# Graph attention layer on one core: a plain store at the tail, Newton tiles in PSUM, and the last group's h in pieces

## What was changed

The tail: the last block's x + h is loaded back from its copy into `out_tail` during the last steps, VectorE (three tiles of four in each half) and ScalarE with GpSimd (the fourth) add the scaled result to it, and SyncE stores it with a plain DMA; each half is turned as soon as its own two banks are copied out. The Newton step: `rs0` and `mean_sum` lie in PSUM, and the order of its multiplications differs. The last group: TensorE first makes the two columns of s1 and s2 for its four tiles, then h in pieces of one matmul each between the turns of the maximum and of r; VectorE takes the h in two halves, one after the factors, one after the first mask; GpSimd makes the low part of that group's node in two halves after steps 15 and 23 of the first block, where it made it before step 0.

```diff
+        with nc.sbuf_tensor("early_p_lo", [P, LS, IB], F32) as early_p_lo:
+            pass
...
-        nrm = sb("nrm", [P, 5, G], F32)
-        mean_sum = sb("mean_sum", [P, 2, G], F32)
+        nrm = sb("nrm", [P, 4, G], F32)
...
+        last_node_t = [early_p_lo[:, LS - 1, 0:2 * F], early_p_lo[:, LS - 1, 2 * F:4 * F]]
+        last_s = psum[:, 0, 2 * P:2 * P + 2 * G].rearrange("p (k o) -> p k o", o=2)
...
-        mean_diff, squares, square_diff, rs0, newton = (nrm[:, n, :] for n in range(5))
+        mean_diff, squares, square_diff = (nrm[:, n, :] for n in range(3))
+        newton = nrm[:, 3, :]
+        rs0 = psum[:, 2, 0:G]
+        mean_sum = psum[:, 2, G:3 * G].rearrange("p (s k) -> p s k", k=G)
...
+            sp.wait_ge(p_lo_ready, NB * T + 2 - U)
+            sp.wait_ge(sum_done, NB * T + 2 - U)
+            sp.dma_start(out_tail, xh_dram[:, bass.ts(NB - 1, TB), :]).then_inc(tail_loaded, 16)
+
+            for half in range(2):
+                tiles = slice(half * TB // 2, (half + 1) * TB // 2)
+                sp.wait_ge(scaled, (NB - 1) * TB + (half + 1) * 3)
+                sp.wait_ge(tail_added, half + 1)
+                sp.dma_start(out_t[:, (NB - 1) * TB + tiles.start:(NB - 1) * TB + tiles.stop, :],
+                             out_tail[:, tiles, :]).then_inc(tail_stored, 16)
...
-            pool.wait_ge(factors_ready, 3)
-            low_node(NG - 1, XS - 1)
...
+                if first:
+                    for half in range(2):
+                        for k in range(U):
+                            low(b * T + (half + 1) * U + k, k)
+                        low_of_last_group(half, last=(half == 1))
+                with pool.Fori(3 if first else 1, Q) as q:
...
-                pool.dma_start(out_t[:, (NB - 1) * TB + tiles.start:(NB - 1) * TB + tiles.stop, :],
-                               out_tail[:, tiles, :], accum_op=ALU.add).then_inc(acc_stored, 16)
...
+                nc.gpsimd.tensor_tensor(out_tail[:, half * TB // 2, :], out_tail[:, half * TB // 2, :],
+                                        scaled_tail[:, half, :], ALU.add).then_inc(tail_added, 1)
...
-                    nc.vector.scalar_tensor_tensor(out=newton, in0=rs0, scalar=-0.5, in1=rs0, op0=ALU.mult,
-                                                   op1=ALU.mult).then_inc(newton_done, 1)
+                    nc.vector.scalar_tensor_tensor(out=newton, in0=rs0, scalar=-0.5, in1=var_eps[:, s % 2, :],
+                                                   op0=ALU.mult, op1=ALU.mult).then_inc(newton_done, 1)
...
-                    nc.vector.tensor_tensor(newton, newton, var_eps[:, s % 2, :], ALU.mult).then_inc(newton_done, 1)
+                    nc.vector.tensor_tensor(newton, newton, rs0, ALU.mult).then_inc(newton_done, 1)
...
+            dve.wait_ge(last_s_ready, 1)
+            nc.vector.tensor_copy(s_cols[:, T - G:T, :], last_s).then_inc(s_ready, 1)
+            dve.wait_ge(s_ready, (NG - 1) * PG + 1)
+            nc.vector.tensor_reduce(s2_max[:, 0:1], s2, AX_X, ALU.max).then_inc(s2_max_ready, 1)
...
+            take_last_h(0)
             dve.wait_ge(factors_ready, 3)
...
                     nc.vector.tensor_copy(r_buf[:, 0, columns], psum[:, S0 + half, :]).then_inc(r_copied, 1)
+                take_last_h(1)
...
+            for k in range(G):
+                if k % PG == 0:
+                    pe.wait_ge(node_t_ready, (NG - 1) * PG + k // PG + 1)
+                for kf in range(KF):
+                    last = last_part(k, slice(F, FD), last_s[:, k, :], kf)
+            last.then_inc(last_s_ready, 1)
+            last_h(0, 0)
             pe.wait_ge(s2_max_ready, 1)
...
+            last_h(0, 1)
+            last_h(1, 0)
             pe.wait_ge(exps_ready, 1)
             nc.tensor.transpose(psum[0:T, 0, 0:P], r_cols, ident[:, :]).then_inc(r_ready, 1)
+            last_h(1, 1)
...
+            for k in range(PG, G):
+                for kf in range(KF):
+                    last_h(k, kf)
```

More of the change, by code:

```diff
@@ L117, in gat_layer @@
         weights2, exps = row_max, gate
+        scaled_tail = r_buf[:, :, 0:F]
         xh_rows = ring_f[:, 6:8, :].rearrange("p s (k f) -> p (s k) f", f=F)
@@ L142, in gat_layer @@
         s_ready = sem("s_ready")
+        last_s_ready = sem("last_s_ready")
+        last_h_ready = sem("last_h_ready")
         h_used = sem("h_used")
@@ L169, in gat_layer @@
         scaled = sem("scaled")
-        odd_scaled = sem("odd_scaled")
+        tail_loaded = sem("tail_loaded")
+        tail_drained = sem("tail_drained")
+        tail_scaled = sem("tail_scaled")
+        tail_added = sem("tail_added")
+        tail_stored = sem("tail_stored")
         acc_stored = sem("acc_stored")
@@ L280, in _ @@
             block_of_rows(NB - 1, 0, last=True)
+            sp.wait_ge(p_lo_ready, NB * T + 2 - U)
[7 more added lines that the diff above has]
+                             out_tail[:, tiles, :]).then_inc(tail_stored, 16)
+            sp.wait_ge(tail_stored, 32)
             sp.wait_ge(second_pass_ready, 1)
             with sp.If(sp.value_load(second_pass[0:1, 0:1]) > 0):
-                sp.wait_ge(acc_stored, 16 * (NB + 2))
+                sp.wait_ge(acc_stored, 16 * NB)
                 sp.dma_start(s1_dram.rearrange("t p -> p t"), s1, allow_slow_non_contiguous=True)\
@@ L328, in _, with low_of_last_group @@
             pool.dma_start(r_dram, r_turned).then_inc(acc_stored, 16)
-            pool.wait_ge(factors_ready, 3)
-            low_node(NG - 1, XS - 1)
+            def low_of_last_group(half, last):
+                if half == 0:
+                    pool.wait_ge(hi_ready, NG)
+                    pool.wait_ge(h_used, 2 + NG * PG)
+                pair = slice(half * PG, (half + 1) * PG)
+                tiles = slice((NG - 1) * G + half * PG, (NG - 1) * G + (half + 1) * PG)
+                done = nc.gpsimd.tensor_tensor(node_lo[:, tiles, :], node[XS - 1][:, pair, :],
+                                               node_hi[:, tiles, :].bitcast(F32), ALU.subtract)
+                if last:
+                    done.then_inc(lo_ready, 1)
             def low(step, k, free=True):
@@ L347, in block_of_rows @@
                 for k in range(U):
+                    if first and k == LS - 1:
+                        pool.wait_ge(last_h_ready, PG)
                     low(b * T + k, k, not first or k >= LS)
@@ L350, in block_of_rows @@
                         add_out(b - 1)
-                with pool.Fori(1, Q) as q:
+                if first:
[4 more added lines that the diff above has]
+                with pool.Fori(3 if first else 1, Q) as q:
                     for k in range(U):
@@ L360, in _ @@
                 block_of_rows(b)
+            pool.wait_ge(tail_loaded, 16)
             for half in range(2):
-                tiles = slice(half * TB // 2, (half + 1) * TB // 2)
-                pool.wait_ge(scaled, (NB - 1) * TB + (half + 1) * TB // 4)
-                pool.wait_ge(odd_scaled, (half + 1) * TB // 4)
-                pool.dma_start(out_t[:, (NB - 1) * TB + tiles.start:(NB - 1) * TB + tiles.stop, :],
-                               out_tail[:, tiles, :], accum_op=ALU.add).then_inc(acc_stored, 16)
-            pool.wait_ge(acc_stored, 16 * (NB + 2))
+                pool.wait_ge(tail_scaled, half + 1)
+                nc.gpsimd.tensor_tensor(out_tail[:, half * TB // 2, :], out_tail[:, half * TB // 2, :],
+                                        scaled_tail[:, half, :], ALU.add).then_inc(tail_added, 1)
+            pool.wait_ge(acc_stored, 16 * NB)
             pool.wait_ge(second_pass_ready, 1)
@@ L398, in high_node, with copy_turned @@
                 nc.scalar.activation(node_hi[:, bass.ts(g, G), :], node[s], ACT.Copy).then_inc(hi_ready, 1)
-            def copy_turned(g, pair):
+            def copy_turned(g, pair, last=False):
                 act.wait_ge(turned, g * PG + pair + 1)
-                nc.scalar.activation(node_t[pair], psum[:, pair, :], ACT.Copy).then_inc(node_t_ready, 1)
+                to = last_node_t if last else node_t
+                nc.scalar.activation(to[pair], psum[:, pair, :], ACT.Copy).then_inc(node_t_ready, 1)
             def group(g, s, ahead=3, free=True, first=False):
-                copy_turned(g, 0)
+                copy_turned(g, 0, ahead == 0)
                 if ahead >= 1:
                     nodes(g + 1, (s + 1) % XS, free)
-                copy_turned(g, 1)
+                copy_turned(g, 1, ahead == 0)
                 if first:
@@ L539, in _ @@
                 act.wait_ge(out_turned, 2 * (NB - 1) + part + 1)
[L540 to L543, removed]
+                nc.scalar.activation(scaled_tail[:, part, :], psum[:, W0 + 2 * part, 0:F], ACT.Copy,
+                                     scale=denom[:, 1, part * TB // 2:part * TB // 2 + 1]).then_inc(tail_scaled, 1)
             act.wait_ge(second_pass_ready, 1)
@@ L618, in scales, with take_h @@
                     scale_step(g, s, n)
-            def take_h(g, s, pair, stored=None, last=False):
```

(65 more changed lines are left out.)

## The computation

```python
# x: (8192, 256) f32, adj: (8192, 8192) int32 of 0 and 1 (0.4% ones), W: (256, 256), a: (512, 1)
node = jnp.maximum(_layernorm(x, axis=-1), 0.0)
h = node @ W
s1 = h @ a[:256, 0]
s2 = h @ a[256:, 0]
e = leaky_relu(s1[:, None] + s2[None, :], negative_slope=0.01)
e = jnp.where(adj > 0, e, NEG_INF)
return x + h + softmax(e, axis=1) @ node
```

## Baseline

| what | value |
|---|---|
| time, median of 3 | 1546.38 us |
| profiled execution: its time / its span | 1546.52 us / 1544.7 us |
| granted TensorE clock, mean | 0.995 |
| busy share PE, DVE, ACT, POOL | 97%, 90%, 88%, 83% |
| a product of the first stage (8 matmul instructions, L893) | 1.75 us |
| a turn of a pair of tiles (L883) | 0.44 us |
| GpSimd's subtraction of one group (L318), mean | 2367 ns |
| last group's h taken, VectorE, end | 94.98 us |
| first masked weights (L697), start | 98.67 us |
| first row of four low products (L941) in the even pace of the main stage, start | 107.96 us |
| last product of the last block, end | 1527.77 us |
| last accumulating store issued | 1538.07 us |

### Profiler output for the unedited kernel

The page is one execution under the profiler, slowest core; times in us unless marked ns, Lnnn a source line. Parts: engine busy times, 40 slices in busy tenths (PEclk is TensorE's granted clock), DMA queues, the critical chain, the costliest instruction groups (busy, mean ns, idle before and its releaser), DMA issues.

```text
span 1544.7 us, 25385 instructions
## 1 busy us (share of the span) xinstructions
PE 1502.5 (97%) x6741; PEld 1238.4 (80%) x6741; DVE 1394.4 (90%) x1910; ACT 1358.5 (88%) x1768; POOL 1282.6 (83%) x546
## 2 busy tenths in 40 slices
PE   6889999999999999999999999999999999999996
PEld 5778888788888888788887888788887888888885
DVE  8979999899989999899998999899998999889993
ACT  6879988988889888998899888898889988998883
POOL 2469988798888888798888988798887988888883
PEclk9999999999999999999999999999999999999998
DMA  9686655665557555575556555575555755565552
GB/s 321 228 280 209 212 193 191 178 219 195 197 194 216 190 190 191 177 234 197 192 198 195 192 193 196 193 217 190 190 190 181 230 195 195 190 191 193 193 186 28
DMA packets 104809, 306.75 MB, mean 199 GB/s; under 512 B 5168, under 2 KB 38192, under 8 KB 104768
## 3 DMA queue, kind: packets, MB, share of 16 engines
q1 hardware_dynamic: 96400, 297.82, 55.5%
q0 software_dynamic: 8368, 8.42, 3.7%
HBM read 281.02 MB, written 25.20 MB: 198 GB/s over the span
## 4 chain that ended last, share of the span: by engine, by line
PE 89%; ACT 5%; DVE 3%; issue 2%; DMA 0%; POOL 0%; SPq 0%; ACTq 0%; DVEq 0%; POOLq 0%
PE psum L935 28%; PE psum L941 28%; PE psum L937 28%; PE psum L893 3%; ACT psum L444 1%; ACT acc L492 1%; ACT p_hi L466 1%; PE psum L985 1%; DVE ring L631 1%; ACT acc L484 1%; PE psum L975 1%; DVE stats L573 1%; DMA x_sb<-x 0%; ACT sums_sb L473 0%; PE psum L883 0%
## 5 line engine op out<-in xcount | busy, mean ns | idle before, releaser
L338 POOL TENSOR_TENSOR p_lo<-ring,p_hi 128x1024 fp32r<-128x1024 f32 x512 | 1234.4, 2475 | 179.1 <-ACT p_hi L466 176.6
L935 PE MATMUL psum<-p_hi,node_hi 128*128 128x512 f32 x2048 | 800.8, 391 | 3.9 <-ACT acc L492 2.3
L710 DVE SCALAR_TENSOR_TENSOR ring<-psum,f,ring 128x512 f32<-128x512 f32 x1022 | 720.5, 745 | 92.9 <-ACT psum L444 87.7
L937 PE MATMUL psum<-p_hi,node_lo 128*128 128x512 f32 x2048 | 797.9, 390 | 0.0
L444 ACT ACTIVATE psum<-r_buf,neg_f,f 128x512 f32<-128x512 f32 x1022 | 751.9, 766 | 0.3 <-issue 0.2
L466 ACT ACTIVATE p_hi<-ring 128x1024 fp32r<-128x1024 f32 x511 | 541.5, 1060 | 119.1 <-PE psum L941 118.4
L727 DVE TENSOR_TENSOR psum<-psum,ring 128x1024 f32<-128x1024 f32 x504 | 615.3, 1221 | 0.1
L941 PE MATMUL psum<-p_lo,node_hi 128*128 128x512 f32 x2048 | 555.9, 390 | 0.1
L935 PEld LDWEIGHTS psum<-p_hi,node_hi 128*128 128x128 f32 x2048 | 385.0, 188 | 86.3 <-ACT acc L492 5.3
L941 PEld LDWEIGHTS psum<-p_lo,node_hi 128*128 128x128 f32 x2048 | 384.7, 188 | 81.3 <-POOL p_lo L338 1.1
L937 PEld LDWEIGHTS psum<-p_hi,node_lo 128*128 128x128 f32 x2048 | 385.3, 188 | 78.9
(11 more groups left out here) (78 smaller groups left out, 236.2 us busy)
## 6 DMA issues: line engine op xcount, KB each, us to landing
ring<-adj_t SPq DMA_DIRECT2D x256, 1024.0 KB, 4.7
x_sb<-x SPq DMA_DIRECT2D x16, 512.0 KB, 5.7
out<-ring SPq DMA_DIRECT2D x16, 512.0 KB, 3.0
x_plus_hw<-ring SPq DMA_DIRECT2D x16, 512.0 KB, 4.0
out<-acc POOLq DMA_DIRECT2D x7, 1024.0 KB, 13.6
r_buf<-r_rows SPq DMA_DIRECT2D x7, 512.0 KB, 5.4
out<-ring POOLq DMA_DIRECT2D x2, 512.0 KB, 6.1
wx<-w SPq DMA_DIRECT2D x1, 256.0 KB, 3.7
```

Source lines behind the costliest of these rows:

```text
L338: nc.gpsimd.tensor_tensor(p_lo[:, k % LS, :], ring_f[:, k, :], p_hi[:, k % HS, :].bitcast(F32), ALU.subtract).then_inc(p_lo_ready, 1)
L710: nc.vector.scalar_tensor_tensor(out=ring_f[:, k, columns], in0=psum[:, W0 + half, :], scalar=f1[:, bass.ts(jt, 1)], in1=ring[:, k, column ...
L935: nc.tensor.matmul(psum[:, bank, :], node_hi[:, jt, features(bank)], p_hi[:, jt % HS, columns(bank)], start=(jt == 0), stop=False)
L937: nc.tensor.matmul(psum[:, bank, :], node_lo[:, jt, features(bank)], p_hi[:, jt % HS, columns(bank)], start=False, stop=False)
```

## A guess before measuring

VectorE was taken to pace the stage of groups at 5.26 us, with TensorE pacing after the change. 1546.4 - 8.5 - 9.2 = 1528.7; predicted 1528.5 us, 1523.5 to 1534.5 holding it 8 times in 10.

## On the chip

The kernel now needs 0.71% less time.

| | before | after |
|---|---|---|
| time, median | 1546.99 us (4 runs, 1546.12 to 1547.61) | 1536.2 us (4 runs, 1534.95 to 1536.48) |
| ratio, 95% interval | 1 | 0.9929 [0.9912, 0.9946] |
| span of the profiled execution | 1544.7 us | 1534.3 us |
| last turn of the first stage, start | 90.00 us | 81.74 us |
| maximum of s2 over the tiles (L630 / L723), start | 94.16 us | 84.16 us |

The kernel is 10.8 us faster, where 18 were forecast. The table shows where the rest went: at the first mask the kernel is 10 us ahead, two steps later only 3.9, at the last product 2.85; the tail adds 7.5.

What follows compares the result with a forecast made beforehand.

Steps and rivals of the forecast that it cites:

- the stretch between the first stage and the even pace: From the last group's maximum into the first steps: earlier maximum against later loads and late products, net 0.
- the 1.7 us gained at the maximum: Last group: 3.50 us of both products shrink to two-column parts, about 1.8 us, so the maximum comes 1.7 us earlier.
- a wait of 3 us for this load: Losing case, first steps: the late adjacency load holds them by 3 us; with the other two failures, about 1549 us.
- the failure of both gains: Losing case: long Newton step only moves and plain store waits like the accumulating one; with late load, about 1549 us.
- The Newton tiles, forecast 8.5: Stage of groups: Newton step stops waiting for GpSimd, TensorE then paces; about 12 groups at 0.7 us, 8.5 us less.
- The rival, that the wait would move to VectorE's next operation that reads SBUF: Stage of groups: long Newton step only moves to another instruction; part of the 1549 us case, slower given 0.01.
- The tail, forecast 9.2: Kernel end: addition in VectorE's scaling and plain stores landing in 3.0 us replace accumulating stores; span ends 9.2 us earlier.
- GpSimd's two later halves and TensorE's late products: First block: GpSimd halves of 1.2 us should be hidden; TensorE's first step gets 1.75 us, inside the stretch given 0.

Runs made afterwards that it cites:

- two loads ahead: The changed kernel with the adjacency loads for slots 2 and 3 and for slots 4 and 5 both issued ahead of the last group's final store: 1529.92 us, ratio 0.9887.

## Afterwards

### Why the prediction was right in direction and too large

**The main cause of the miss.** The change took 10.8 us off where 18 were forecast. Most of the gap, 4.3 us, is the last group's h in pieces, which made the kernel slower since it delayed the adjacency loads; the forecast had put that stretch at 0. The last x + h was finished behind the first mask, at 91.88 us. SyncE, which has the load for slots 2 and 3 behind the stores of that x + h in its program, had waited 8.1 us for it. It issued the two stores, and the load at 93.18, 4.51 us after the first mask began, where the kernel before issued it 2.38 us ahead of the first mask (96.29 against 98.67). The load landed after 7.49 us and VectorE stood idle for 5.98 us. With that load alone moved ahead of the stores the kernel took 1529.69 us in place of 1536.2; with the pieces undone, and the Newton tiles and the plain tail kept, 1531.94. Both are faster than the change as it was.

**The step that failed: the stretch between the first stage and the even pace, forecast 0.** The forecast saw that the stores and loads would leave some 5 us later against the work, and that step 2 would wait. It set the wait off against the 1.7 us gained at the maximum, with 4.7 us, the median of such loads, as the least time of the load. In the kernel before, step 2 begins 8.33 us after that load is issued (96.29 to 104.62) and the load takes 6.8 us, so 1.5 us were to spare. Measured was a shift of 6.89 us (2.38 + 4.51) and a landing of 7.49 us, 0.7 us more than before; less the 1.5 us this gives 6.1 us, and the wait was 5.98. Both terms were too small, the shift by 1.9 us and the landing by 2.8. The row for this very load in the kernel before would have given 6.8 in place of 4.7. The forecast named a wait of 3 us for this load, but only together with the failure of both gains.

The landing itself is not what the change made worse. The load stands right behind two stores of 512 KB in all six kernels, and it took 6.8 us before the change, 8.0 with the Newton tiles alone and without the pieces, 7.49 after, 7.3 and 7.1 with one and two loads ahead. Only the changed kernel waited for it 6 us. With one load ahead no other load was issued within 9 us behind it, and it still took 7.3 us, so the stores ahead are the likely reason that it is slower than the median; no run had it without them.

The Trainium skill, "DMA: Bandwidth & Descriptors", section "Queues, rings and completion order", says that on each DMA engine descriptors are consumed in ring order. The trace agrees as far as it goes: the stores issued at 92.05 and 92.52 us landed after 3.0 and 4.5 us, and the load issued behind them at 93.18 landed last, at 100.67.

**The clock was left out.** TensorE was idle for 4.86 us ahead of step 2, and its eight high products then took 3.78 us (104.01 to 107.79) at a granted clock of 0.50, the lower of the two levels, against 1.86 us in the next step (108.94 to 110.80). The four low products took 1.15 us against 0.91. The idle time and these 1.9 and 0.2 us are 7.0 us, of the 1440.76 - 1433.64 = 7.12 us between the change as it was and the one with the load ahead. In that one the clock stayed at full from 80 to 112 us.

**The gain at the maximum was right.** The last turn of the stage to the maximum took 2.42 us after the change (81.74 to 84.16) and 4.16 before (90.00 to 94.16): 1.74 us, 1.7 forecast. With the load ahead this gain is kept: 1529.69 against 1531.94 without the pieces, 2.25 us. In the traces 0.8 us of the difference between these two lie behind the maximum (1433.64 against 1434.44 us to the last product): with the pieces the granted clock was 1.00 from 88 to 95 us, without them 0.64.

**The Newton tiles, forecast 8.5, gave 7.65 us by themselves** (1547.08 to 1539.43). The forecast reckoned 12 groups at 0.7 us, which is 8.4. The maximum came 9.0 us earlier in that trace, more than forecast, but 1.1 us were lost between it and the last product. There the granted clock was 0.50 from 88 to 95 us, and the 16 turns of r took 3.60 us against 2.05 before the change; the forecast had no term for that. The reason was right. The 1.23 us of a 128x4 operation was a wait: its three operands lay in SBUF, and it ended at 60.92 us, when GpSimd's subtraction ended at 60.91. With one operand in PSUM it took 0.146 us inside such a subtraction, and the round of a group fell from 5.26 to 4.36 us, TensorE's own work. The rival, that the wait would move to VectorE's next operation that reads SBUF, did not come about. The next with two SBUF inputs, the difference of the half means, starts at 60.42 us, just behind GpSimd's end at 60.35, and took 187 ns on average against 163 before. That is in part luck of the schedule: an operation with two SBUF inputs in the midst of the subtraction did not occur there, so no run shows that it would have passed.

The Trainium skill, "SBUF — State Buffer", section "Who interferes with whom", states it as a rule: "A DVE instruction with two SBUF inputs contends with a GpSimd instruction that reads SBUF". This case's trace agrees, with 1,230 ns against 146.

**The tail, forecast 9.2, gave 7.5 us** (16.93 to 9.4 us in the traces, 1539.43 to 1531.94 by the runs). The turn behind the last product and the scalings went as forecast, a little faster: 3.43 us from the last product to the last scaling, 3.73 forecast. The term that was mis-sized is the last: from the last scaling to the end of the span 4.0 us were forecast, 3.0 of them the landing of a store, and 5.95 measured. The second store landed 3.7 us after its issue at 1528.4, at some 1532.1, and the span ran on for 2.2 us more, where the forecast left 1.0.

**GpSimd's two later halves and TensorE's late products cost nothing that shows,** as forecast: with both in place and the load ahead, the time from the maximum to the last product is 1433.64 us, against 1433.61 before the change. In the same stretch that kernel had the full clock where the one before had 0.58, so a small cost may be hidden by this; no run separates the two.

**Sum.** Newton tiles 7.65, tail 7.49, less 4.26 for the pieces (1536.2 - 1531.94): 10.9 us, against 10.8 measured. The three add up by construction, as each kernel adds one part to the one before it; each part was taken in this one order only. Against the forecast terms of 8.5, 9.2 and 0 they fall short by 0.9, 1.7 and 4.3 us.

### What to carry to other kernels

When work is moved off the critical path, follow what it releases: here the queue waited for the moved work before its stores, and a load that was wanted first stood behind them in the same program. Price such a load by its own landing in that stretch of the trace, not by the median of all, count how long ahead of its first use it is issued, and issue it ahead of the stores when its own buffer is free. An operation on a few elements that takes a microsecond is waiting; compare its end with the end of what GpSimd does, and put one operand of it in PSUM.

### What the runs showed of the hardware

- A 128x4 operation of VectorE with only SBUF operands, started while GpSimd's subtraction of 2.37 us ran, took 1.04 us and ended with it; with one operand in PSUM it took 0.146 us on average, in the midst of a subtraction. The size was expected, the exactness (0.01 us between the two ends) was not.
- Not expected: with the h pieces between the turns TensorE had the full clock in the first stretch behind the maximum (granted 1.00 from 88 to 95 us, where the kernel before had 0.58 from 98 to 105, and the one with the Newton tiles alone 0.50 from 88 to 95), but lost it two steps later, after idling 4.9 us; with the load ahead it never lost it.
- Not expected: one megabyte loaded right behind two stores of 512 KB took 6.8 to 8.0 us to land in all six kernels, against a median of 4.7 us over all such loads of the kernel before.
- The two last stores landed 3.0 and 3.7 us after their issue, and the span ended some 2.2 us after the second.
